# The last stage of a convolution with four gated experts: other pieces for TensorE, other order on VectorE

### What does this kernel compute?

```python
y = relu(_batchnorm(depthwise_conv3x3(x, dw_w), bn1_scale, bn1_bias))
q = einsum('nchw,dc->ndhw', y, proj_w) + proj_b
weights = softmax(-abs(gamma) * dist2(q, prototypes), axis=1)        # 4 experts
expert_out = einsum('nchw,eoc->neohw', y, expert_w)
mixed = einsum('neohw,nehw->nohw', expert_out, weights)
out = relu(_batchnorm(mixed, bn2_scale, bn2_bias) + x)               # statistics over n, h, w
```

### What does the change do?

TensorE gets pieces 1, 3, 5, 7, 9, 11, 13 and 14, but of piece 3 only the first 37 tiles (three banks) and of piece 14 only the first 25 (two banks); VectorE gets the rest of these two, and no longer piece 13. The sums of piece 3 lie in psum[1], all others in psum[0]. TensorE sums x of piece 1 and one bank of piece 3 before it averages the statistics, and the other two banks of piece 3 right after the averages. VectorE scales its five pieces of TensorE's (1, 3, 5, 7, 9) in a row ahead of its own parts; then, before it writes scaled values to psum[1], it waits until piece 3 is evicted. GpSimd starts on norm_ready and scales 11, 13 and the share of 14. Piece 0 is split at tile 25. SyncE and ScalarE follow a new order.

```diff
-PE_PIECES = [1, 3, 5, 7, 9, 11, 14]
-POOL_SCALES = PE_PIECES[5:]
-OTHER_PIECES = [i for i in range(PIECES) if i not in PE_PIECES]
-FIRST_HALF = PIECE_TILES // 2
-OTHER_PARTS = [(0, 0, FIRST_HALF), (0, FIRST_HALF, PIECE_TILES)] + [(i, 0, PIECE_TILES) for i in OTHER_PIECES[1:]]
-OUT_ORDER = [0, 1, 2, 3, 4, 5, 6, 7, 8, 10, 9, 12, 11, 13, 15, 14]
 BANK_TILES = [13, 12, 12, 12]
+HALF_TILES = BANK_TILES[0] + BANK_TILES[1]
+PE_PIECES = [1, 3, 5, 7, 9, 11, 13, 14]
+PE_BANKS = {i: 4 for i in PE_PIECES} | {3: 3, 14: 2}
+PE_TILES = {i: sum(BANK_TILES[:n]) for i, n in PE_BANKS.items()}
+DVE_SCALES, POOL_SCALES = PE_PIECES[:5], PE_PIECES[5:]
+OTHER_PARTS = [(0, 0, HALF_TILES), (0, HALF_TILES, PIECE_TILES), (2, 0, PIECE_TILES), (3, PE_TILES[3], PIECE_TILES)]
+OTHER_PARTS += [(i, 0, PIECE_TILES) for i in (4, 6, 8, 10, 12, 15)] + [(14, PE_TILES[14], PIECE_TILES)]
+POOL_SCALES_BEHIND = {6: 11, 8: 13, 14: 14}
+OUT_ORDER = [(1, 0), (3, 0), (0, 0), (0, HALF_TILES), (2, 0), (5, 0), (3, PE_TILES[3]), (4, 0), (7, 0), (6, 0), (9, 0), (8, 0), (10, 0), (11, 0),
+             (12, 0), (15, 0), (13, 0), (14, PE_TILES[14]), (14, 0)]
...
+        def sums_of(k):
+
+            return psum[1] if k == 1 else psum[0]
+
...
+            for i, first in OUT_ORDER:
+                if i in PE_PIECES and first == 0:
+                    if PE_BANKS[i] == 2:
+                        sp.wait_ge(evacuated_half, PE_PIECES.index(i) + 1)
+                    else:
+                        sp.wait_ge(out_ready_pe, PE_PIECES.index(i) + 1)
+                    part = slice(i * PIECE, i * PIECE + PE_TILES[i] * OWN)
+                    sp.dma_start(out[:, part], mixed[:, part]).then_inc(out_stored, 16)
+                else:
+                    n = other_part(i, first)
+                    part = slice(i * PIECE + first * OWN, i * PIECE + OTHER_PARTS[n][2] * OWN)
+                    sp.wait_ge(out_ready, n + 1)
+                    sp.dma_start(out[:, part], mixed[:, part]).then_inc(out_stored, 16)
+                if (i, first) in ((1, 0), (0, HALF_TILES)):
                     load_own(i + X_PLACES)
...
+            def banks_of(k, banks):
+
+                first = 0
+                for bank, n in enumerate(BANK_TILES[:PE_BANKS[PE_PIECES[k]]]):
+                    if bank in banks:
+                        yield sums_of(k)[:, bank * BANK:bank * BANK + n * OWN], first, n, bank
+                    first += n
+
+            def take_x(k, banks):
+
+                i = PE_PIECES[k]
+                for there, first, n, bank in banks_of(k, banks):
+                    if k >= 2 and bank == 0:
+                        pe.wait_ge(evacuated_half, 1 if k == 2 else k)
+                    if k >= 2 and bank == 2:
+                        pe.wait_ge(out_ready_pe, 1 if k == 2 else k)
+                    nc.tensor.matmul(there, ident[:, :], x_res(i)[:, first:first + n].rearrange("p t o -> p (t o)"),
+                                     start=True, stop=False)
+
+            def take_mixture(k):
+
+                for there, first, n, bank in banks_of(k, range(4)):
+                    at = PE_PIECES[k] * PIECE_TILES + first
+                    nc.tensor.matmul(there, ident[:, :], mixed[:, at * OWN:(at + n) * OWN], start=False, stop=False)
+                    done = nc.tensor.matmul(there, term_ones[:, :], shift_terms[:, 0:n, :].rearrange("p t o -> p (t o)"),
+                                            start=False, stop=True)
+                    if bank in (1, PE_BANKS[PE_PIECES[k]] - 1):
+                        done.then_inc(pe_summed, 1)
+
+
+            pe.wait_ge(ident_ready, 1)
+            pe.wait_ge(gated, UNITS)
+            pe.wait_ge(x_res_in[PE_PIECES[0]], 16)
+            take_x(0, range(4))
+            pe.wait_ge(x_res_in[PE_PIECES[1]], 16)
+            take_x(1, (2,))
...
             pe.wait_ge(aggregated, PAIRS + 1)
             nc.tensor.matmul(psum[1][:, BANK:BANK + OWN], all_mean[:, :], mv2[:, :, 0], start=True, stop=True).then_inc(averages, 1)
             pe.wait_ge(centred, 2)
             nc.tensor.matmul(psum[1][:, 0:OWN], all_mean[:, :], spread2[:, :], start=True, stop=True).then_inc(averages, 1)
...
+            pe.wait_ge(var_ready, 2)
+            take_x(1, (0, 1))
             for k, i in enumerate(PE_PIECES):
...
+                if k >= 2:
+                    pe.wait_ge(x_res_in[i % X_PLACES], 16 * (i // X_PLACES + 1))
+                    take_x(k, range(4))
                 if i in POOL_SCALES:
                     pe.wait_ge(scaled_pool, POOL_SCALES.index(i) + 1)
                 else:
                     pe.wait_ge(scaled, k + 1)
                 pe.wait_ge(shift_ready, 1)
...
+                take_mixture(k)
...
-            pool.wait_ge(split_done, 1)
+            pool.wait_ge(norm_ready, 2)
...
+                if part[0] in POOL_SCALES_BEHIND:
+                    i = POOL_SCALES_BEHIND[part[0]]
+                    end = PE_TILES[i]
+                    piece = mixture[:, i * PIECE_TILES:i * PIECE_TILES + end, :]
+                    nc.gpsimd.tensor_tensor(piece, piece, aff2[:, 0, :].unsqueeze(1).broadcast_to([P, end, OWN]),
                                             ALU.mult).then_inc(scaled_pool, 1)
...
+            def relu(i, first):
+
+                n = other_part(i, first)
+                act.wait_ge(summed, n + 1)
+                part = mixed[:, i * PIECE + first * OWN:i * PIECE + OTHER_PARTS[n][2] * OWN]
+                nc.scalar.activation(part, part, ACT.Relu).then_inc(out_ready, 1)
...
+                nc.scalar.activation(mixed[:, i * PIECE:split], sums_of(k)[:, 0:BANK_TILES[0] * OWN], ACT.Relu)
+                nc.scalar.activation(mixed[:, split:split + rest], sums_of(k)[:, BANK:BANK + rest], ACT.Relu).then_inc(evacuated_half, 1)
+                if PE_BANKS[i] > 2:
+                    act.wait_ge(pe_summed, 2 * k + 2)
+                    nc.scalar.activation(mixed[:, split + rest:i * PIECE + PE_TILES[i] * OWN].rearrange("p (j q) -> p j q", q=rest),
+                                         sums_of(k)[:, 2 * BANK:PE_BANKS[i] * BANK].rearrange("p (j q) -> p j q", q=BANK)[:, :, 0:rest],
+                                         ACT.Relu).then_inc(out_ready_pe, 1)
+
+            for i, first in OUT_ORDER:
+                if i in PE_PIECES and first == 0:
                     relu_of_pe(i)
                 else:
-                    relu(i)
+                    relu(i, first)
...
+            for i in DVE_SCALES:
+                own = mixture[:, i * PIECE_TILES:i * PIECE_TILES + PE_TILES[i], :]
+                nc.vector.tensor_tensor(own, own, every_tile(PE_TILES[i]), ALU.mult).then_inc(scaled, 1)
             for k, (i, first, end) in enumerate(OTHER_PARTS):
-
-                if k < len(PE_PIECES) - len(POOL_SCALES) + 1 and k != 1:
-                    own = mixture[:, PE_PIECES[max(k - 1, 0)] * PIECE_TILES:(PE_PIECES[max(k - 1, 0)] + 1) * PIECE_TILES, :]
-                    nc.vector.tensor_tensor(own, own, every_tile(PIECE_TILES), ALU.mult).then_inc(scaled, 1)
                 own = mixture[:, i * PIECE_TILES + first:i * PIECE_TILES + end, :]
+                if k == 0:
+                    dve.wait_ge(evacuated_half, 2)
+                if k == 1:
+                    dve.wait_ge(out_ready_pe, 2)
```

More of the change, by code:

```diff
@@ L141 @@
 X_PLACES = R_SLOTS + RING_SLOTS + LATE_SLOTS
-PE_PIECES = [1, 3, 5, 7, 9, 11, 14]
-POOL_SCALES = PE_PIECES[5:]
-OTHER_PIECES = [i for i in range(PIECES) if i not in PE_PIECES]
-FIRST_HALF = PIECE_TILES // 2
-OTHER_PARTS = [(0, 0, FIRST_HALF), (0, FIRST_HALF, PIECE_TILES)] + [(i, 0, PIECE_TILES) for i in OTHER_PIECES[1:]]
-OUT_ORDER = [0, 1, 2, 3, 4, 5, 6, 7, 8, 10, 9, 12, 11, 13, 15, 14]
-BANK_TILES = [13, 12, 12, 12]
+BANK_TILES = [13, 12, 12, 12]
+HALF_TILES = BANK_TILES[0] + BANK_TILES[1]
[8 more added lines that the diff above has]
+             (12, 0), (15, 0), (13, 0), (14, PE_TILES[14]), (14, 0)]
+assert len(OUT_ORDER) == len(set(OUT_ORDER)) == len(PE_PIECES) + len(OTHER_PARTS)
 TERM_AT = 32
@@ L286, in build, with other_part @@
         scale_again = psum[1][:, 4 * BANK - OWN:]
+        def sums_of(k):
+            return psum[1] if k == 1 else psum[0]
+        def other_part(i, first):
+            return [part[:2] for part in OTHER_PARTS].index((i, first))
         def unit_psum(u):
@@ L482, in _ @@
                 load_own(i)
[L483 to L497, removed]
+            for i, first in OUT_ORDER:
[12 more added lines that the diff above has]
+                if (i, first) in ((1, 0), (0, HALF_TILES)):
                     load_own(i + X_PLACES)
-            sp.wait_ge(out_stored, 16 * (len(PE_PIECES) + 1 + len(OTHER_PARTS)))
+            sp.wait_ge(out_stored, 16 * (len(PE_PIECES) + len(OTHER_PARTS)))
         @block.tensor
@@ L625, in _ @@
             nc.tensor.matmul(psum[1][:, 0:OWN], all_mean[:, :], spread2[:, :], start=True, stop=True).then_inc(averages, 1)
-            pe.wait_ge(ident_ready, 1)
+            pe.wait_ge(var_ready, 2)
+            take_x(1, (0, 1))
```

(3 more changed lines are left out.)

### What did one profiled run look like?

The page is one execution under the profiler, slowest core; times in us unless marked ns, Lnnn a source line. Parts: engine busy times, 40 slices in busy tenths (PEclk is TensorE's granted clock), DMA queues, the critical chain, the costliest instruction groups (busy, mean ns, idle before and its releaser), DMA issues.

```text
span 1230.6 us, 27160 instructions; the slowest of 8 cores (1219.9 to 1230.6 us)
## 1 busy us (share of the span) xinstructions
PE 1158.7 (94%) x11076; PEld 800.7 (65%) x11076; DVE 998.9 (81%) x2056; ACT 858.4 (70%) x772; POOL 310.0 (25%) x404
## 2 busy tenths in 40 slices
PE   8989999998999999989969999999999999999868
PEld 5433444443434343434359999999999999999834
DVE  8777878787888877878847778889887789888997
ACT  5877988888888888978845555655666556655535
POOL 5323345555354343534400000000000000000066
PEclk9988999999999999999979999999999999999989
DMA  7989999999999999999976888888877667777458
GB/s 208 310 276 311 319 331 336 327 323 330 332 320 327 331 328 313 331 315 338 325 241 203 246 258 267 259 261 258 268 232 229 217 216 231 250 224 213 128 210 340
DMA packets 156979, 340.94 MB, mean 277 GB/s; under 512 B 44916, under 2 KB 105272, under 8 KB 148664
## 3 DMA queue, kind: packets, MB, share of 16 engines
q1 hardware_dynamic: 148792, 338.72, 85.1%
q0 software_dynamic: 8064, 0.50, 0.5%
HBM read 223.52 MB, written 115.61 MB: 276 GB/s over the span
## 4 chain that ended last, share of the span: by engine, by line
PE 68%; DMA 19%; DVE 6%; ACT 4%; issue 2%; SPq 1%; DVEq 0%
PE psum L617 35%; PE psum L525 21%; DMA taps_x_kept_then_mixture<-in_x 14%; PE psum L535 10%; ACT taps_x_kept_then_mixture L710 3%; DMA n_conv_then_y_then_x_own<-conv_scratch 3%; DMA n_conv_then_y_then_x_own<-conv_of_last_columns 1%; DVE taps_x_kept_then_mixture L989 1%; DVE psum L987 1%; SPq L455 1%; PE psum L555 1%; ACT n_conv_then_y_then_x_own L751 1%; DVE taps_x_kept_then_mixture L949 1%; DMA taps_x_kept_then_mixture<-conv_scratch 1%; PE psum L637 0%
## 5 line engine op out<-in xcount | busy, mean ns | idle before, releaser
L617 PE MATMUL psum<-xperts_projection_linear,n_conv_then_y_then_x_own 128*128 128x196 f32 x3072 | 511.8, 329 | 3.9 <-ACT n_conv_then_y_then_x_own L751 3.8
L617 PEld LDWEIGHTS psum<-xperts_projection_linear,n_conv_then_y_then_x_own 128*128 128x128 f32 x3072 | 509.1, 190 | 6.5 <-ACT n_conv_then_y_then_x_own L751 6.2
L525 PE MATMUL psum<-taps_x_kept_then_mixture 128*32 128x392 f32 (+2 forms) x4608 | 380.8, 473 | 36.6 <-ACT taps_x_kept_then_mixture L710 26.7
L710 ACT ACTIVATE taps_x_kept_then_mixture<-taps_x_kept_then_mixture 16x2688 f32<-16x2688 f32 x128 | 311.5, 2434 | 47.2 <-DMA taps_x_kept_then_mixture<-in_x 46.9
L525 PEld LDWEIGHTS psum<-taps_x_kept_then_mixture 128*32 128x32 f32 x4608 | 178.9, 111 | 240.2 <-issue 227.7
L833 DVE COPY taps_x_kept_then_mixture<-taps_x_kept_then_mixture 32x2688 f32<-32x2688 f32 x128 | 203.0, 1586 | 100.0 <-DMA taps_x_kept_then_mixture<-in_x 98.8
L875 DVE BATCH_NORM_STATS2 ept_and_stats_then_x_own<-n_conv_then_y_then_x_own 128x6 f32<-128x392 f32 x512 | 252.4, 556 | 17.2 <-ACT n_conv_then_y_then_x_own L732 13.8
L751 ACT ACTIVATE n_conv_then_y_then_x_own<-n_conv_then_y_then_x_own,affine 128x1024 f32<-128x1024 f32 x192 | 226.7, 1227 | 7.3 <-DMA n_conv_then_y_then_x_own<-conv_scratch 4.7
L732 ACT ACTIVATE n_conv_then_y_then_x_own<-psum 128x1568 f32<-128x1568 f32 x128 | 188.5, 1473 | 32.9 <-PE psum L535 29.7
L535 PE MATMUL psum<-taps_x_kept_then_mixture,and_projection_and_shift 32*32 32x392 f32 (+1 forms) x2048 | 193.4, 448 | 0.0
L693 POOL TENSOR_TENSOR ept_and_stats_then_x_own<-ept_and_stats_then_x_own,affine 128x1568 f32<-128x1568 f32 (+2 forms) x5 | 14.1, 2846 | 556.4 <-DVE and_projection_and_shift L976 556.4
(11 more groups left out here) (128 smaller groups left out, 557.5 us busy)
## 6 DMA issues: line engine op xcount, KB each, us to landing
taps_x_kept_then_mixture<-in_x SPq DMA_DIRECT2D x128, 784.0 KB, 10.7
conv_scratch<-n_conv_then_y_then_x_own SPq DMA_DIRECT2D x128, 672.0 KB, 10.4
n_conv_then_y_then_x_own<-conv_scratch SPq DMA_DIRECT2D x32, 560.0 KB, 5.8
n_conv_then_y_then_x_own<-conv_scratch SPq DMA_DIRECT2D x15, 784.0 KB, 5.9
n_conv_then_y_then_x_own<-conv_of_last_columns SPq DMA_DIRECT2D x52, 224.0 KB, 3.5
out<-taps_x_kept_then_mixture SPq DMA_DIRECT2D x14, 784.0 KB, 4.9
conv_of_last_columns<-taps_x_kept_then_mixture SPq DMA_DIRECT2D x29, 336.0 KB, 6.9
ept_and_stats_then_x_own<-in_x_own SPq DMA_DIRECT2D x7, 784.0 KB, 7.7
```

Of the source, the lines that this page charges most:

```text
L525: nc.tensor.matmul(psum[p % 2][h * POS + a * EDGE:h * POS + (a + 1) * EDGE, j * BANK + first:j * BANK + end], taps_at[:, block % 2, 2 * (p ...
L617: done = nc.tensor.matmul(unit_psum(u)[:, t, 0:COLUMNS], y_of(u)[:, g, t * P:(t + 1) * P], weights[:, g, :], start=g == 0, stop=g == G - 1)
L710: nc.scalar.activation(x_ring[BELOW_AT:BELOW_AT + len(TOP), p % X_SLOTS, :, 0:DOWN], x_ring[BASE_AT:BASE_AT + len(TOP), p % X_SLOTS, :, GR ...
```

### What were the times without the change?

| what | value |
|---|---|
| time, median of 3 runs | 1233.56 us (1232.26 to 1234.61) |
| profiled execution, own time | 1232.41 us |
| its span (slowest core, core 5) | 1230.6 us |
| PE busy over the span | 1158.7 us, 94% |
| DVE busy | 998.9 us, 81% |
| ACT busy | 858.4 us, 70% |
| POOL busy | 310.0 us, 25% |
| last stage, from the first scaled piece to the end | 1180.7 to 1230.6 us |
| spans of the 8 cores | 1219.9 to 1230.6 us |

### What did the forecast say?

It took TensorE and ScalarE to bound the last stage: last eviction at 1226.8 instead of 1226.95, a gain of 0.1 us, against clock costs and 0.3 back. Sum 0 to +0.6 us; forecast 1233.8 us, range 1230.8 to 1236.3.

### What happened to the run time?

The kernel now needs 1.0% more time.

The changed kernel took 1248.07 us (median of 5 runs, 1245.39 to 1249.56), the kernel before 1234.61 us beside it (5 runs, 1232.26 to 1235.63). The ratio is 1.0105, with a 95% interval from 1.0086 to 1.0123: 1.05% slower, 13 us.

The account below looks back on a forecast made before the run.

Parts of the forecast that it names:

- VectorE scale TensorE's five pieces from 1180.7 to 1188.9: Start of the last stage: VectorE scales 1, 3, 5, 7, 9 first, at 1.7 us each, 1.3 for piece 3.
- TensorE stand 4.7 us before piece 7: Last stage: TensorE waits from 1194.2 to 1198.9 for piece 5's banks, giving back its 6 us lead.
- the sum: Net effect of all terms on the kernel's time: +0.6 us at most, 0 at least.
- the clock for pieces 1 and 3: TensorE idles before the first scaled piece, may start both at 0.50; piece 3 frees its banks about 1 us late.
- its case to the slower side: Pieces 1 and 3 both run at half clock, piece 0 and everything behind it start 3 us late: 1236.5 us.
- A warmer clock at the two averages gives 0.3 back: At the two averages before the scaled pieces, TensorE's clock, 0.61 before, is higher and saves 0.3 us.
- If ScalarE's order costs less than I reckon, up to 4 us are gained: Last stage, faster side: ScalarE's eviction of piece 5 behind piece 2's relu costs less; gain up to 4 us.

### Why was the prediction wrong?

The prediction was 1233.8 us with a range of 1230.8 to 1236.3; measured were 1248.07. The main cause of the measured outcome is one line to which the prediction gave no term: GpSimd no longer waits for VectorE's split of the shift. The split's four small operations then took 7.88 us instead of 0.83. With that line put back alone, the last stage was 7.5 us shorter and the kernel 0.50% slower than before (interval 0.27 to 0.72%) instead of 1.05%; put alone into the kernel before, it made that kernel 0.85% slower (interval 0.59 to 1.10%), and the split 10.38 us long.

Point by point:

- The prediction had VectorE scale TensorE's five pieces from 1180.7 to 1188.9. This is the step that failed. It took the split at its old 0.83 us and started the stage from there. With GpSimd at work beside it the split took 7.88 us, and the first scaling began at 1188.71 on the profiled core, 8.04 us after the copy of the scale instead of 0.98. All later terms were added to a start that was 7 us too early. The five scalings themselves took 8.16 us, as reckoned.
- Why the split is slow and the large scalings are not: the split's operations had all their operands in SBUF, the scalings read their second operand, the scale, from PSUM. With the split's first operand moved to PSUM and GpSimd still early, the four took 0.19 to 0.20 us each. The Trainium skill, "SBUF — State Buffer", section "Who interferes with whom", says that VectorE and GpSimd share a port pair that is locked for a whole instruction, taken by a copy or cast in a two-port mode and, on the read side, by an operation with two SBUF inputs; and that a VectorE instruction with at most one SBUF input outside those modes does not contend. The trace agrees: casts (1.72 and 3.40 us) and two-input operations (1.73 and 0.93 us) waited, operations with a PSUM input did not. In which mode the casts ran, no run here shows.
- The prediction had TensorE stand 4.7 us before piece 7, since ScalarE evicts piece 5 only behind the relu of piece 2. This held: 4.34 us on all eight cores, each time ended by ScalarE's eviction of piece 5.
- The clock at that stand was not in the sum. It fell to 0.50 while TensorE stood, and x of piece 7 took 5.57 us instead of 2.80 (4.27 to 5.57 by core), up to 2.8 us more. The prediction had named the clock for pieces 1 and 3 only. With GpSimd's old wait back the kernel was still 0.50% slower than before, where the prediction's sum said 0 to 0.6 us (up to 0.05%), and its stage was 4.1 us longer. On the three of its cores where VectorE waited for nothing, the last eviction of TensorE's sums came 50.2 us into the stage instead of 47.2, and 2.8 of these 3.0 us are this term.
- The prediction said that pieces 1 and 3 may start at 0.50 and piece 0 then starts 1 us late, 3 us in its case to the slower side. It held in kind: after the change VectorE waited 1.53 us for the eviction of piece 3 on the profiled core, and up to 2.99 us on the others. With GpSimd's old wait it waited 1.57 to 2.77 us on five of the eight cores, and not at all on the other three.
- "A warmer clock at the two averages gives 0.3 back". On the profiled core each pair of matmuls took 0.41 us instead of 0.64, and the stretch from the aggregation to the copy of the scale 6.75 instead of 7.21 us: 0.46 back.
- "If ScalarE's order costs less than I reckon, up to 4 us are gained". With TensorE's sums evicted first and GpSimd's wait put back, TensorE had no stand before piece 7 and the last eviction came 5.0 us earlier than with the wait alone, but the kernel only drew level with the one before (ratio 1.0003). The DMA engines were then full almost from the first store to the end. The prediction had no term for them.

The 11.6 us of the longer stage, so far as the runs part them (medians of the eight cores, one execution each): 7.5 us go with GpSimd's early start, 1.8 us with the order of the evictions, and 2.3 us remain with both put right. These 2.3 us lie behind the last eviction: it came 2.0 us earlier than in the kernel before (45.2 against 47.2 us into the stage), but the end followed 8.15 us behind it instead of 3.83. In the timed executions 2.3 us would be 0.19%, inside the interval of that kernel's ratio (0.9983 to 1.0022). The DMA engines began 4 us later there on most cores, as the new order stores piece 1 first and not half of piece 0. That this is the reason is read from the traces, and no run tests it.

### What carries over to other kernels?

A wait between VectorE and GpSimd may be there for more than its data: before loosening it, list the VectorE operations that then run beside GpSimd and look where their operands lie. A short operation with all operands in SBUF, on the critical path, can last as long as a whole GpSimd operation, and a chain of them pays once for each; put one operand in PSUM or keep GpSimd back. When work is summed ahead for an engine, follow its buffers through the order in which the next engine frees them, and count the clock that falls in the stand as well as the stand. Then ask whether the stores can follow: computing that ends earlier gains only what the DMA engines have to spare.

### What did the runs show of the hardware that was not expected?

- The delays of the split's four operations follow GpSimd's queue one for one (elements of GpSimd's operations, and time of VectorE's: 800, 768, 1568, 384 elements: 1.72, 1.73, 3.40, 0.93 us; 768, 800, 1568, 1568: 1.66, 1.80, 3.40, 3.42 us). Between two of VectorE's small operations GpSimd always had its next one going, so the chain of four paid four times. GpSimd itself was not held up: 1.87, 1.80, 3.5 us as elsewhere.
- The same program began the sums of piece 1 at full clock on some cores and at half clock on others. With GpSimd's old wait put back, TensorE summed the last x before piece 1 at half clock (3.03 us) on four cores, stood 1.85 to 1.87 us, and took 0.94 us for the first product on three cores, but 1.73 us on a fourth with the same 3.03 and 1.85 us. On the two cores where that x had run at full clock (1.61 us), the stand was 3.28 us and the product took 1.20 to 1.73 us. VectorE's wait for the eviction of piece 3 was 0 on the three cores with the short first product and 1.57 to 2.77 us on the rest. What decides between the two clocks here stays open.
